# A new order of all steps in a two-layer attention, expert and top-k kernel

### Which function is being tuned?

```python
x = x + xattn0(layernorm(x), ctx, mask)     # softmax(q ctx^T / 16) ctx, masked, 1601 keys
x = x + moe(layernorm(x), Wr, Wg, Wu, Wd)   # 8 experts of 256, each token goes to 2
x = x + xattn1(layernorm(x), W_qkv, W_o, betas, gate, log_tau, ctx)
x = x + bitffn(layernorm(x), w1, w2)        # 256 -> 1024 -> 256

def moe(x):                                 # top 2 of softmax(x @ Wr), weights renormalised
    for i in range(8):
        h = silu(x @ Wg[i]) * (x @ Wu[i]);  out += w_i * (h @ Wd[i])
def xattn1(x):                              # K = V = ctx, all 1601 keys
    scores = coef * (x @ W_qkv[:256].T) @ ctx^T
    thr = top_k(scores, 54)[..., -1:]       # only the 54 largest scores of a row are kept
    att = softmax(where(scores < thr, -inf, scores));  return (att @ ctx) @ W_o.T
def bitffn(x):                              # rows quantised to 8 bits, weights to -1, 0, 1
    h = gelu(bitlinear(x, w1));  return bitlinear(h, w2)
```

### Which lines change?

The list ORDER is replaced by another with the same steps. On every engine the order differs, and with it the slots of the rings. At the end, tile 6's search takes its last rounds earlier against tile 7's, so that tile 6's cut, read-out and residual update stand ahead of tile 7's threshold. The quantisation of the second weight matrix (`wqs.2`, `wqb.2`) stands behind the first group of experts. A `wd` step may now come ahead of the `wg` step of its expert tile: whichever comes first reads the expert's number, and the value is read again where another tile's load has come between. The list is cut here to the start, the stretch between the two expert groups, the end of the second group, and the last searches.

```diff
@@ -71,109 +71,109 @@
 ORDER = """
-ldx.0 stats.1.0 aggr.1.0 var.1.0 rstd.1.0 norm.1.0 xT.1.0 xTe.1.0 ldx.2 ldk.1.0.3 ldk.1.0.1 s1.0.1 ldk.1.0.2 s1.0.2
-mask.0 ldx.3 ldx.1 ldk.1.0.0 ldv.1.0.0 fixed stats.1.2 stats.1.1 s1e.0.1 ldv.1.0.1 s1.0.0 s1e.0.2 s1e.0.0 s1.0.3
...
-wqs.2 x1.4 pvm.1.5.0 scat.0.1 pT.1.5.3 pvm.1.5.1 pTe.1.5.2 s1e.6.1 scat.1.1 pvm.1.5.2 s1e.6.0 wd.0.2 s1.7.1 s1.6.2
-s1e.7.1 pTe.1.5.3 scat.3.1 xgl.0.0 xgl.0.1 xgT.0.0 pvm.1.5.3 xgl.0.3 wqb.2 xgT.0.1 egap.0 x1.5 xgTe.0.0 xgl.0.2 GU.0.0
...
-pvm.1.6.3 pTe.1.7.0 pT.1.7.1 pT.1.7.2 pTe.1.7.1 upd.1.0 x1.6 router.2 rt1.2 pT.1.7.3 pTe.1.7.3 upd.1.1 upd.0.0
-stats.3.1 pvm.1.7.0 gat.2.0 pTe.1.7.2 egap.2 upd.0.1 aggr.3.1 var.3.1 stats.3.0 aggr.3.0 gat.3.1 var.3.0 pvm.1.7.1
-rstd.3.1 rstd.3.0 norm.3.1 upd.2.0 pvm.1.7.2 pvm.1.7.3 norm.3.0 x1.7 xT.3.0 stats.2.3 xT.3.1 gat.2.1 gat.3.0 xTe.3.0
-aggr.2.3 xTe.3.1 qT.0 qTe.0 var.2.3 qT.1 qTe.1 rstd.2.3 norm.2.3 upd.2.1 upd.3.0 stats.3.2 xT.2.3 s3.0.2 rt2.2 xTe.2.3
-router.3 s3.0.1 ldv.3.2.1 upd.3.1 stats.3.3 aggr.3.3 aggr.3.2 s3e.0.2 var.3.3 ldv.3.2.0 rt1.3 egap.3 var.3.2 rt2.3
-rank.1 s3.0.0 rstd.3.3 s3e.0.1 pos.1 rstd.3.2 s3.0.3 scat.7.0 s3e.0.0 s3e.0.3 norm.3.2 wg.1.0 s3.1.2 norm.3.3 xT.3.2
-xTe.3.2 s3e.1.2 pairL.0 wd.1.0 xT.3.3 ldk.3.1.2 s3.1.3 s3.1.1 scat.5.0 scat.5.1 qT.2 scat.6.1 s3e.1.3 qTe.2 ldk.3.1.3
-s3.1.0 s3e.1.1 s3.2.2 xTe.3.3 scat.7.1 pairH.0 maxH.0.0 maxL.0.0 repL.0.0 ldk.3.1.0 s3e.1.0 ldk.3.1.1 s3e.2.2 maxL.0.1
-qT.3 scat.6.0 repH.0.0 scat.4.1 pairH.1 s3.2.3 wg.1.1 s3e.2.3 maxH.0.1 scat.4.0 s3.2.0 s3e.2.0 maxH.1.0 s3.2.1
-repH.0.1 repH.1.0 pairL.1 xgl.1.0 maxH.0.2 qTe.3 xgl.1.1 s3e.2.1 s3.3.3 xgT.1.0 maxH.1.1 xgTe.1.0 repH.0.2 xgT.1.1
...
-maxH.2.6 ldv.3.1.1 ye.1.13 yst.1.12 maxL.3.1 pTe.3.1.1 mul.1.14 merge.2 down.1.14 ye.1.14 ldv.3.1.3 pvm.3.1.0 pT.3.1.2
-rc3.1 maxH.3.1 yst.1.13 wo.0 thr.2 repL.3.1 repH.3.1 exp3.2 pvm.3.1.1 maxL.3.2 yst.1.14 ldv.3.1.2 gat.4.0 maxH.3.2
-pT.3.1.3 pTe.3.1.2 pvm.3.1.2 cut.2.0 gat.4.1 x3.0 pT.3.2.0 repH.3.2 ldk.3.2.0 upd.4.0 pTe.3.1.3 pvm.3.1.3 repL.3.2
-gat.5.0 pTe.3.2.0 upd.4.1 cent.0 aTe.1 gat.5.1 pT.3.2.1 maxH.3.3 wo.1 gat.6.0 upd.5.0 pvm.3.2.0 sq4.0 stats.3.4
...
-repH.6.5 pT.3.5.3 repL.7.0 ldv.3.6.2 fin.1 pTe.3.5.3 up.3.0 ldv.3.7.0 maxH.6.6 maxH.7.2 rc3.5 xinv.4 merge.6 xscl.4
-maxL.7.1 up.3.1 ldv.3.6.0 thr.6 gdeq.2 gelu.3.1 repH.7.2 gelu.3.0 cut.6.0 pvm.3.5.3 aTe.5 xdeq.4 wo.5 ldv.3.6.1 xmul.4
-x3.5 maxH.7.3 sq4.5 q4.4 q4e.4 repL.7.1 repH.7.3 maxL.7.2 maxH.7.4 dn.2 fin.2 pT.3.6.0 repH.7.4 maxH.7.5 repL.7.2
-repH.7.5 maxL.7.3 maxH.7.6 up.4.0 merge.7 ldv.3.6.3 thr.7 cut.7.0 va4.5 cut.7.1 pTe.3.6.0 pvm.3.6.0 pT.3.6.1 cent.5
-rs4.5 cut.7.3 pT.3.6.2 pTe.3.6.1 xabs.5 cut.7.2 pvm.3.6.1 up.4.1 pT.3.6.3 pTe.3.6.2 xmx.5 pvm.3.6.2 gelu.4.0 xinv.5
-xdeq.5 rc3.6 xscl.5 gabs.3.0 ldv.3.7.1 pTe.3.6.3 pvm.3.6.3 aTe.6 wo.6 pT.3.7.0 x3.6 pTe.3.7.0 gmx.3 store.2 pT.3.7.1
-ldv.3.7.3 cent.6 pTe.3.7.1 ginv.3 pvm.3.7.0 xmul.5 gelu.4.1 xabs.6 q4.5 gabs.4.0 gmx.4 pT.3.7.2 q4e.5 ginv.4 sq4.6
-va4.6 pvm.3.7.1 rc3.7 gmul.3 pT.3.7.3 rs4.6 xmx.6 up.5.0 xinv.6 pTe.3.7.2 up.5.1 xscl.6 gmul.4 xmul.6 pTe.3.7.3 h4T.3
-ldv.3.7.2 gelu.5.1 pvm.3.7.2 gelu.5.0 pvm.3.7.3 store.1 xdeq.6 h4e.3 gabs.5.0 aTe.7 gmx.5 ginv.5 q4.6 wo.7 gdeq.5 x3.7
-h4T.4 q4e.6 gdeq.3 cent.7 gmul.5 sq4.7 va4.7 up.6.1 rs4.7 xabs.7 dn.3 h4e.4 up.6.0 fin.3 xmx.7 h4T.5 xinv.7 gelu.6.1
...
+ldx.0 ldk.1.0.1 ldx.1 ldx.2 ldx.3 ldk.1.0.0 ldk.1.0.2 ldv.1.0.3 ldk.1.0.3 ldv.1.0.1 ldv.1.0.0 ldv.1.0.2 stats.1.0
+aggr.1.0 var.1.0 rstd.1.0 norm.1.0 xT.1.0 stats.1.2 xTe.1.0 stats.1.1 mask.0 s1.0.1 stats.1.3 aggr.1.1 aggr.1.3 s1.0.0
...
+down.0.14 pvm.1.6.1 ye.0.14 yst.0.14 pvm.1.6.2 pvm.1.6.3 pTe.1.7.0 gat.0.0 wqs.2 pT.1.7.2 x1.6 wqb.2 pTe.1.7.2
+pvm.1.7.0 gat.0.1 gat.3.0 pT.1.7.1 pT.1.7.3 pvm.1.7.2 pTe.1.7.3 pTe.1.7.1 gat.1.1 upd.0.0 pvm.1.7.1 upd.0.1 gat.1.0
+stats.3.0 aggr.3.0 var.3.0 pvm.1.7.3 rt2.1 rstd.3.0 xT.2.2 gat.3.1 norm.3.0 xTe.2.2 x1.7 xT.3.0 stats.2.3 xTe.3.0 qT.0
+aggr.2.3 var.2.3 upd.3.0 rstd.2.3 upd.1.0 qTe.0 gat.2.1 norm.2.3 router.2 upd.3.1 xT.2.3 rt1.2 s3.0.2 xTe.2.3 router.3
+upd.1.1 s3e.0.2 stats.3.1 gat.2.0 s3.0.3 rt1.3 egap.2 s3e.0.3 aggr.3.1 rank.1 var.3.1 s3.0.0 rstd.3.1 pos.1 s3.0.1
+s3e.0.0 upd.2.0 wg.1.0 scat.6.1 s3e.0.1 stats.3.3 upd.2.1 pairH.0 scat.4.0 wd.1.0 maxH.0.0 wd.1.1 scat.5.0 pairL.0
+wg.1.1 repH.0.0 scat.5.1 norm.3.1 maxH.0.1 ldv.3.2.2 scat.6.0 xT.3.1 ldv.3.2.1 xTe.3.1 maxL.0.0 wg.1.3 scat.7.1 qT.1
+repH.0.1 scat.7.0 repL.0.0 qTe.1 aggr.3.3 maxH.0.2 scat.4.1 s3.1.1 maxL.0.1 s3.1.2 s3e.1.1 ldk.3.1.1 repH.0.2 s3.1.3
+repL.0.1 s3e.1.2 ldk.3.1.2 var.3.3 stats.3.2 s3.1.0 maxH.0.3 s3e.1.3 xgl.1.0 maxL.0.2 xgl.1.1 s3e.1.0 wd.1.3 aggr.3.2
+repH.0.3 egap.3 xgl.1.3 ldk.3.1.0 pairH.1 var.3.2 maxH.0.4 rstd.3.2 xgT.1.0 xgTe.1.0 xgl.1.5 xgT.1.1 maxH.1.0 GU.1.0
+xgTe.1.1 xgl.1.2 ldv.3.2.0 pairL.1 repH.0.4 GU.1.1 silu.1.0 wg.1.5 upc.1.0 maxL.1.0 mul.1.0 norm.3.2 rstd.3.3 xgT.1.3
+maxH.0.5 down.1.0 nmax.0 xgTe.1.3 xgl.1.7 upc.1.1 wg.1.2 repL.1.0 xgT.1.5 ye.1.0 xgT.1.2 GU.1.3 xgTe.1.5 silu.1.1
...
+upc.1.11 yst.1.13 down.1.14 silu.1.11 maxH.2.5 mul.1.11 pT.3.0.2 maxL.2.3 ye.1.14 pT.3.0.1 yst.1.14 pTe.3.0.2 maxH.3.4
+pTe.3.0.1 down.1.11 maxL.3.2 pT.3.0.3 pvm.3.0.1 ye.1.11 pTe.3.0.3 yst.1.11 repH.3.4 repH.2.5 pvm.3.0.2 ldv.3.1.0
+ldk.3.2.1 maxH.3.5 ldk.3.2.3 repL.3.2 pT.3.1.1 gat.4.0 ldv.3.1.1 pT.3.1.0 ldk.3.2.0 pvm.3.0.3 repH.3.5 gat.4.1 aTe.0
+ldv.3.1.3 pTe.3.1.0 rt2.2 ldk.3.2.2 pTe.3.1.1 maxH.3.6 gat.5.0 pT.3.1.2 wo.0 gat.5.1 upd.4.0 pvm.3.1.0 maxH.2.6
+gat.7.0 upd.4.1 stats.3.4 merge.2 aggr.3.4 ldv.3.1.2 rc3.1 thr.2 var.3.4 upd.5.0 exp3.2 rstd.3.4 x3.0 gat.6.0 norm.3.4
+maxL.3.3 xT.3.4 xTe.3.4 gat.7.1 cent.0 upd.5.1 qT.4 pTe.3.1.2 upd.7.0 stats.3.5 pT.3.1.3 gat.6.1 qTe.4 merge.3 thr.3
...
+ldv.3.7.0 xmx.3 x3.4 maxH.6.6 exp3.6 maxH.7.1 merge.6 rc3.5 pTe.3.5.3 ginv.0 thr.6 sq4.4 repL.7.0 pvm.3.5.3 gmul.0
+va4.4 gdeq.0 ldv.3.6.3 repH.7.1 xdeq.3 ldv.3.6.2 aTe.5 ldv.3.7.1 cut.6.0 wo.5 h4T.0 up.2.0 gelu.2.0 maxL.7.1 pT.3.6.0
+gelu.2.1 rc3.6 maxH.7.2 h4e.0 gabs.2.0 pTe.3.6.0 pT.3.6.1 cent.4 pvm.3.6.0 repH.7.2 xabs.4 gmx.2 xinv.3 maxH.7.3
+pT.3.6.2 ldv.3.7.2 pTe.3.6.2 x3.5 pTe.3.6.1 ginv.2 repL.7.1 dn.0 sq4.5 repH.7.3 pvm.3.6.1 va4.5 rs4.4 xmx.4 xscl.3
+gmx.1 maxH.7.4 xdeq.4 xmul.3 rs4.5 gmul.2 pvm.3.6.2 gdeq.1 fin.0 ginv.1 maxL.7.2 gmul.1 repH.7.4 pT.3.6.3 h4T.2
+pTe.3.6.3 h4T.1 h4e.2 repL.7.2 h4e.1 maxH.7.5 q4.3 pvm.3.6.3 cent.5 ldv.3.7.3 xinv.4 maxL.7.3 q4e.3 aTe.6 xscl.4
+xabs.5 wo.6 xmul.4 repH.7.5 up.3.1 q4.4 x3.6 q4e.4 gelu.3.1 maxH.7.6 up.4.0 gelu.4.0 up.4.1 xmx.5 dn.1 merge.7 xinv.5
+gelu.4.1 thr.7 xscl.5 cut.7.0 xmul.5 up.3.0 fin.1 gelu.3.0 pT.3.7.0 cut.7.1 dn.2 pTe.3.7.0 gabs.3.0 store.0 q4.5
+pT.3.7.1 q4e.5 pvm.3.7.0 sq4.6 gmx.3 ginv.3 gdeq.3 cent.6 pTe.3.7.1 va4.6 cut.7.2 rs4.6 gmul.3 xabs.6 pT.3.7.2 xmx.6
+gabs.4.0 xdeq.6 up.5.0 gdeq.2 pTe.3.7.2 h4T.3 xdeq.5 up.5.1 h4e.3 pvm.3.7.2 gmx.4 ginv.4 xinv.6 fin.2 gelu.5.0 cut.7.3
+gelu.5.1 pT.3.7.3 pvm.3.7.1 store.1 gabs.5.0 pTe.3.7.3 gmul.4 xscl.6 rc3.7 gmx.5 pvm.3.7.3 xmul.6 store.2 ginv.5 q4.6
+h4T.4 aTe.7 q4e.6 wo.7 gmul.5 up.6.0 x3.7 up.6.1 sq4.7 cent.7 dn.3 xabs.7 gelu.6.1 va4.7 h4T.5 rs4.7 h4e.4 fin.3
...
 """
@@ -474,6 +474,16 @@
 
         @block.sync
         def _(sp):
+            chosen = {}
+
+            def expert_of(g, j):
+
+                if (g, j) not in chosen:
+                    chosen.clear()
+                    sp.wait_ge(tile_done, n("pos", g))
+                    chosen[g, j] = sp.value_load(tile_e[0:1, g, j:j + 1], min_val=0, max_val=E - 1)
+                return bass.ds(chosen[g, j], 1)
+
             x_v = x.rearrange("(t p) d -> p t d", p=P)
             for step in STEPS:
                 op, key = step[0], step[1:]
@@ -530,22 +540,20 @@
                     sp.dma_start(ys[g][j * P:(j + 1) * P, :], y_sb[:, i % NY, :]).then_inc(y_out[i % NY], 16)
                 elif op in ("wg", "wd"):
                     g, j = key
+                    expert = expert_of(g, j)
                     if op == "wg":
-                        if g < NG:
-                            sp.wait_ge(tile_done, n("pos", g))
-                            expert = sp.value_load(tile_e[0:1, g, j:j + 1], min_val=0, max_val=E - 1)
                         i = WG_USE[step]
                         if i >= NWG:
                             sp.wait_ge(GU_done, n("GU", *WG_BY[i - NWG][1:]))
                         for a, w in enumerate((Wg, Wu)):
-                            which = w[bass.ds(expert, 1), :, :] if g < NG else w[j:j + 1, :, :]
+                            which = w[expert, :, :]
                             sp.dma_start(wg_ring[:, i % NWG, a, :, :], which.rearrange("one (k p) f -> p (one k) f", p=P)) \
                               .then_inc(wg_in[i % NWG], 16)
                     else:
                         i = WD_USE[step]
                         if i >= NWD:
                             sp.wait_ge(down_done, n("down", *WD_BY[i - NWD][1:]))
-                        which = Wd[bass.ds(expert, 1), :, :] if g < NG else Wd[j:j + 1, :, :]
```

(26 more changed lines are left out.)

91 lines of the change are left out of this document (56 added, 35 removed).

### What did one profiled run look like?

How to read it: one execution, slowest core, us unless ns; L and a number is a source line. 1 busy time by engine, 2 the same in 40 slices (tenths; PEclk the granted TensorE clock), 3 DMA queues, 4 the chain that set the end, 5 groups by cost and what they waited for, 6 DMA issues and landing times.

```text
span 410.8 us, 6772 instructions
## 1 busy us (share of the span) xinstructions
PE 354.3 (86%) x2108; PEld 283.7 (69%) x2114; DVE 285.6 (70%) x698; ACT 188.1 (46%) x355; POOL 70.8 (17%) x151
## 2 busy tenths in 40 slices
...
GB/s 235 278 217 108 229 344 282 328 271 206 312 302 268 265 180 119 87 247 184 220 273 239 284 330 270 201 175 14 176 108 194 6 20 52 0 258 6 73 26 53
...
## 3 DMA queue, kind: packets, MB, share of 16 engines
...
...
## 4 chain that ended last, share of the span: by engine, by line
PE 50%; DVE 23%; DMA 10%; issue 8%; SPq 4%; POOL 3%; ACT 1%; POOLq 0%; DVEq 0%; ACTq 0%
PE S L939 13%; PE A L966 10%; PE GU L1022 9%; DVE cand_h L1305 4%; PE O L1032 4%; PE A L970 4%; PE T L953 4%; DVE fold L1317 3%; DVE cand_l L1312 3%; DMA yg<-ys,idx_u 3%; DMA wg_ring<-Wu 2%; DVE fold L1322 2%; DMA xg<-xs 2%; DVE row L1341 2%; DMA ys<-y_sb 2%
## 5 line engine op out<-in xcount | busy, mean ns | idle before, releaser
L1022 PE MATMUL GU<-xgT,wg_ring 128*128 128x128 f32 x480 | 60.4, 281 | 4.4 <-DMA wg_ring<-Wu 2.8
L1022 PEld LDWEIGHTS GU<-xgT,wg_ring 128*128 128x128 f32 x480 | 57.7, 195 | 9.1 <-issue 6.8
L970 PEld LDWEIGHTS A<-pT,v_sb 128*128 128x128 f32 (+1 forms) x416 | 51.5, 200 | 4.3 <-issue 2.6
L692 ACT ACTIVATE pT<-T 128x512 f32<-128x512 f32 (+1 forms) x64 | 32.4, 512 | 48.2 <-PE T L953 42.9
L1305 DVE MAX8 cand_h<-fold 128x8 f32<-128x801 f32 x56 | 54.4, 981 | 0.1
L970 PE MATMUL A<-pT,v_sb 128*128 128x128 f32 (+1 forms) x416 | 53.2, 284 | 1.0 <-ACT pT L692 0.7
L939 PE MATMUL S<-k_sb,qT 128*128 128x400 f32 (+2 forms) x128 | 48.7, 521 | 3.9 <-issue 1.7
L939 PE MATMUL S<-k_sb,xT 128*128 128x400 f32 (+2 forms) x128 | 49.3, 524 | 0.8 <-ACT xT L677 0.8
L966 PE MATMUL A<-v_sb,pT 128*128 128x256 f32 (+1 forms) x208 | 48.5, 380 | 0.0
L1317 DVE MATCH_REPLACE8 fold<-cand_h,fold 128x801 f32<-128x801 f32 x48 | 46.8, 977 | 0.0
L953 PE MATMUL T<-ident,row 128*128 128x128 f32 (+1 forms) x208 | 34.0, 285 | 13.5 <-ACT pT L692 8.1
...
## 6 DMA issues: line engine op xcount, KB each, us to landing
...
```

The costliest lines, as they stand in the source:

```text
L692: act.activation(pT[0:r, i % NPT, :, :].rearrange("p a s -> p (a s)")[:, 0:w], t_bank("pT", *key)[0:r, 0:w], ACT.Copy).then_inc(pTe_done, 1)
L970: mm = pe.matmul(A_bank[:, o * P:(o + 1) * P], v[0:r, a, o * P:(o + 1) * P], pT[0:r, j, a, :], start=m == 0 and o == 0, stop=m == NMC - 1 ...
L1022: mm = pe.matmul(gu_bank(*key)[:, a * F + f * P:a * F + (f + 1) * P], wg_ring[:, w % NWG, a, k, f * P:(f + 1) * P], cols[:, k, :], start=k ...
```

### How long did it take before?

| | before |
|---|---|
| median of 3 timed runs | 409.41 us (408.45 to 416.49) |
| span of the profiled execution | 410.8 us |
| TensorE matmul busy | 354.3 us (86%) |
| VectorE busy | 285.6 us (70%) |
| ScalarE busy | 188.1 us (46%) |
| GpSimd busy | 70.8 us (17%) |
| chain that ended last | PE 50%, DVE 23%, DMA 10%, issue 8% |

### What did the forecast say?

TensorE was taken to set the pace up to about 200 us, VectorE from there to about 390 us. 409.4 - 1.6 + 0.6 - 4 = 404.4 us; predicted 404.5 us, range 397.5 to 411.

### Did it help?

The edit cost 6.1% of the run time.

The new kernel takes 435.1 us (median of five runs, 433.4 to 438.4) against 409.4 us (median of five runs too); the ratio is 1.061, interval 1.057 to 1.065. It is 6% slower. The profiled run is the slowest of the five, at a span of 436.4 us.

The account below looks back on a forecast made before the run.

Parts of the forecast that it names:

- The step that failed first: Up to about 200 us: TensorE sets the pace and the change only rearranges its work; no gain or loss counted.
- The second step that failed: 200 to 300 us: earlier searches of tiles 0 and 3 fill a third of VectorE's 12.0 us idle time, 4 us gained.
- The third term: Last two searches: tile 6's read-out fits under tile 7's search, 1.6 us gained, less about 0.6 us net VectorE work.
- The way named for a slower result: Second-matrix quantisation before first gathers' updates, fewer score matmuls before second group: about 4 us lost each, 417 us; slower 0.06.

Follow-up runs that it names:

- a first mend of the loads: New kernel, load order alone: six fixed loads to start, zeros behind second batch's value loads, third batch's key chunk 3 ahead of a value load; 428.4 us, 1.040.

### Why was the prediction wrong?

**The result was outside the range and on the other side of it.** 404.5 us was forecast, 397.5 to 411; 435.1 us was measured. The main cause is shown in two parts that make up nearly the whole. With the late key loads mended (the zeros and a waiting value load put behind them, six small loads back at the start) the new kernel took 426.05 us, 9.1 us less than the unchanged one on the same chip. With every step from the first gathers on also back in the old order it took 411.6 us, beside 410.6 of the kernel before. So about 9 us are two key chunks that land late in the first attention, and about 14 us are the new order of all that follows: routing, second expert group and searches. Of these 14 the steps behind the last expert tile's store give only about 2 by themselves; the rest comes back only when the order between the first gathers and that store is the old one too.

**The step that failed first: "Up to about 200 us TensorE sets the pace and the change only rearranges what it does."** That holds only while TensorE's inputs are there. The order of the loads is an order too. A 1.9 MB write of zeros, 14.4 us long, was put ahead of a key chunk, and another key chunk behind a value load that had to wait for a later read-out. TensorE, busy without a gap before, stood still for 3.67 and 2.47 us, and each time its clock fell to half, 1.2 GHz, for 3.4 us. The wait is 6.1 us and the half clock costs another 1.6 us or so twice: about 9.3 us. The first gather came 10.9 us late; with the loads mended it came 1.8 us late. The zeros alone, moved so in the kernel before, cost 10.3 us: there TensorE stood still once, for 8.28 us, and lost 2.0 us more to the half clock. The Trainium skill, in "DMA: Bandwidth & Descriptors", section "Queues, rings and completion order", says that each DMA engine consumes the descriptors of a ring in order. The trace agrees: the chunk issued 1.3 us behind the zeros was usable 14.3 us after its issue and 1.2 us after the zeros had landed, where the median key load of this kernel lands in 4.1 to 5.5 us. The Trainium skill's "TensorE: Matmul & The Clock Gate", part 1, gives 1.2 GHz as the state of an idle TensorE and 2.4 GHz as that of a busy one. The trace agrees: the granted clock was full up to both waits and half at their ends.

**The second step that failed: a third of VectorE's idle 12.0 us would be filled, and 4 us gained.** The mechanism was there: between the second group's first `silu` and its first gather VectorE did 66.0 us of work against 55.4. It brought nothing, for two reasons. First, that work ran out: tile 3's threshold stood 7.6 us ahead of tile 4's first scores, where before it stood 6.0 us behind them, and between the second group's first gather and those scores VectorE was busy for 14.1 of 20.2 us, against 15.7 of 17.8. It is tile 4's scores that let the last four searches begin, and they came 17.3 us later than before (297.6 against 280.3). 11.4 us of that were lost by the time of the second group's positions, 5.9 behind them. Second, the read-outs of tiles 0 and 1 and much score work were pushed behind. Tile 1's residual update came 42.5 us behind the second group's first gather and not 9.0, and from that gather to the last threshold TensorE was busy for 98.2 us against 90.8. With everything behind the last expert tile's store in the old order, on mended loads, the kernel took 424.2 us, only 1.8 us less, and VectorE waited 3.91 and 2.78 us for just those two read-outs. With the old order from the first group's gathers on it took 411.6 us.

**The third term was mis-sized: 1.6 us gained at the end, where tile 6's read-out would leave TensorE free for tile 7's, less 0.6 us of added VectorE work.** Tile 6's read-out did leave TensorE before tile 7's threshold. Yet from that threshold to tile 7's transposes it is 2.1 us against 2.4, and from it to the last output 25.6 us against 25.7. The new TensorE order puts other steps of the feed-forward into the freed place. About 0.1 us was gained. The searches themselves took longer: 107.7 us from tile 4's scores to the last threshold against 102.6, with VectorE busy for 99.1 us of it against 101.5. In the new kernel three small steps made VectorE wait 3.22, 2.03 and 2.15 us among rounds that were ready. Moved back, they gave 1.7 us of that stretch, and a new wait of 2.74 us stood at tile 4's maximum; that kernel took 433.3 us, not told from 435.1 by the noise.

**The way named for a slower result was right in part and short in size.** It gave 417 us, for the quantisation ahead of the first updates and for fewer score matmuls ahead of the second group's first expert tile, and 0.06 was far too small a chance. The scores: between the positions and the first `silu` TensorE was busy for 15.2 of 23.8 us against 19.9 of 24.0, and the expert stretch behind it took 68.0 us against 64.2. Right behind the positions TensorE waited 5.15 us for tile 1's normalised rows, because VectorE now had search steps of tile 0 ahead of them, and the clock was at half for some 10 us, from 0.7 us before that wait ended. This is an account of the rows; no run moved the scores or those search steps alone. The quantisation: with it alone moved back ahead of the experts the new kernel took 430.6 us, 1.043 times the kernel before on the same chip, against 1.058 unchanged. Its trace shows the second gathered update 2 us nearer to the gather, but no earlier positions, so the gain has no account. Added, with the three small steps, to a first mend of the loads, it gained nothing: the first gather came 4.0 us later, and the ratio was 1.036 against 1.040, well within the intervals. So its cost beside the late loads is not shown.

**What stays open.** The 14 us behind the first gathers are shown as a whole. Their split is read from the traces alone. With the loads mended, the profile stands above that of the kernel before by 1.8 us up to the first gather, 1.7 in routing, 0.8 less up to the first `silu`, 4.3 in the experts, 1.9 in the gathers and 6.1 in the searches, and the last of them depends on the others, as the run at 424.2 us shows. The routing stretch varies by itself: 23.0, 20.4 and 21.6 us in three profiles with the same order of it. The zeros were moved alone; the second late chunk and the six small loads were not.
